# Turning the normalised rows of tiles 12 to 31 by transposing transfers

## The chip, the cores and the metric

One Trainium2 chip, all 8 cores. Each core runs the same program on its own batch of 4096 tokens of 1024 features, with no traffic between cores. The metric is the time on the device of the slowest core, in microseconds (us), as the median of several runs.

## What is computed

The reference is one transformer layer without causal mask, its attention and its mixture of experts side by side on the same normalised input. Cut to what matters:

```python
xn = _layernorm(x, axis=-1)                       # x: (8, 4096, 1024)
x = x + attn(xn, wq, wk, wv, wo) + ffn(xn, router_w, wg_r, wu_r, wd_r, wg_s, wu_s, wd_s)
# attn: rotary q and k, softmax(q k^T / 32) v, times wo
# ffn: 2 shared experts of width 512 (silu(gate) * up, times wd_s),
#      16 routed experts of width 256, the top 2 of each token, weights renormalised
```

## The kernel before, in words

The work has two blocks. **Stage S** (`phase_s`, up to about 422 us) normalises the 32 tiles of 128 tokens, turns each so that features lie on partitions, and computes the shared experts and the router. The second block (`phase_pa`) computes keys, queries and values from the turned rows, then attention and the routed experts.

The order of stage S is a list written by hand, `first_plan()`. All five engines walk the same list and each does its part of an entry. Its entries:

- ("N", g): normalise tile g. VectorE takes mean and variance of the fp32 rows in `s_x`, GpSimd the root, ACT writes the bf16 rows to `s_xr` (L335), SyncE loads the rows of tile g + 3 (L581) and stores the normalised rows to `xn_rows` (L594), from which the routed experts gather later. From tile 8 on `s_xr` has two buffers in turn, `s_xr_84` and `s_xr_85` in the listings.
- ("T", g): turn tile g. TensorE turns eight 128x128 blocks into PSUM bank 0 (L247), ACT copies them into the token tiles `xvS` (L343), where tile g takes 128 of the 512 tokens of each of eight feature chunks.
- ("R", g): the router's product of tile g (L260), the first reader of the turned rows of a tile, with a wait for its turn.
- ("GU", tt, m): gate and up products of token group tt (four tiles) and part m (L287, L291), m from 0 to 7. For m = 0 it waits for the four tiles of the group.
- ("DN", tt, j): four down products of 128 tokens in two halves (L304). ACT copies each half from PSUM to one of three buffers `s_dst` (L359), and waits for the store of three halves before; SyncE stores it to `out` (L602).
- ("F", k): sixteen products that fold the value and output weights (L272), in groups 4 and 5.
- ("RT", k): the routing tables, in the last group.

For tt from 2 to 6 one round of two parts reads, on TensorE: GU even, T, GU odd, DN of the group before, R. ACT normalises the tile of the next round at the start of DN. In group 7 nothing is turned any more. The first entries (tiles 0 to 11, groups 0 and 1) are interleaved differently; tile 12 is normalised at the end of the first two groups, directly ahead of the four down entries of group 0, which follow each other. GpSimd loads weights with conversion to bf16 (L554, L563, L569), released by gate products.

```python
p.append(("N", g + 1))    # m odd, ahead of GU(tt, m)
p.append(("GU", tt, m))
p.append(("T", g))        # m even
p.append(("DN", tt - 1, m // 2))   # m odd
p.append(("R", g))        # m odd
```

Of the kernel before, what the change touches and what calls it, by code (L numbers as in the profile page):

```python
# [20 lines left out]
NCH = 8  # L21
# [64 lines left out]
def build():  # L86
# [96 lines left out]
    def phase_s():  # L183
# [39 lines left out]
        s_stat, s_pow, s_norm = sem(st, "s_stat"), sem(st, "s_pow"), sem(st, "s_norm")  # L223
        s_tp, s_tev = sem(st, "s_turn"), sem(st, "s_tev")
        s_b1, s_b1e = sem(st, "s_b1"), sem(st, "s_b1e")
# [8 lines left out]
        NB1 = len(b1_no)  # L234

        def tensor(pe):
            pe.wait_ge(s_c, 32)
            for p in plan:
                if p[0] == "T":
                    g = p[1]  # L240
# [10 lines left out]
                elif p[0] == "R":  # L251
                    g, n = p[1], b1_no[p]
                    if g == 0:
                        pe.wait_ge(s_c2, 16)
                    pe.wait_ge(s_tev, g + 1)
                    if n:
# [19 lines left out]
                elif p[0] == "GU":  # L276
# [3 lines left out]
                    if m == 0:  # L280
                        pe.wait_ge(s_tev, 4 * tt + 4)
                    if tt == 0:
# [42 lines left out]
        def scalar(act):  # L325
            act.wait_ge(s_c, 32)
            act.activation(small[:, 60:61], cst[:, C_ZERO:C_ZERO + 1], AF.Tanh)
            for p in plan:
                if p[0] == "N":
                    g = p[1]  # L330
                    act.wait_ge(s_pow, g + 1)
                    if g >= 10:
                        act.wait_ge(s_tp, g - 1)
                        act.wait_ge(s_xst[xrb(g)], 16 * (g // 2 - 4))
                    act.activation(xr[xrb(g)][:, :], xs[xb(g)][:, :], AF.Identity,  # L335
                                   bias=stat[g % 3][:, 17:18], scale=stat[g % 3][:, 16:17]
                                   ).then_inc(s_norm, 1)
                elif p[0] == "T":
                    g = p[1]
# [25 lines left out]
        def vector(dve):  # L365
# [26 lines left out]
            def route(k):  # L392
                own.hold()
                if k == 0:

                    dve.wait_ge(s_norm, NTOK)
                    dve.wait_ge(s_tp, NTOK)
                    dve.wait_ge(s_xst[8], 16 * 12)
# [180 lines left out]
        def sync(sp):  # L579
# [8 lines left out]
            for p in plan:  # L588
                if p[0] == "N":
                    g = p[1]  # L590
                    sp.wait_ge(s_norm, g + 1)
                    if 8 <= g + 3 < NTOK:
                        load(g + 3)
                    sp.dma_start(xn_d[g * 128:g * 128 + 128, :], xr[xrb(g)][:, :]  # L594
                                 ).then_inc(s_xst[xrb(g)], 16)
                elif p[0] == "DN":
                    tt, j = p[1:]
                    for h in range(2):
                        d = 8 * tt + 2 * j + h
                        sp.wait_ge(s_dne, d + 1)  # L600
                        r = tt * 512 + j * 128
                        sp.dma_start(out_d[r:r + 128, h * 512:h * 512 + 512], dst[d % 3][:, :]  # L602
                                     ).then_inc(s_st[d % 3], 16)
# [537 lines left out]
```

## Time and profile before

| | us |
|---|---|
| median of 3 runs | 1978.97 (1978.53 to 1979.95) |
| the profiled execution, its own time | 1981.98 |
| its span, on the slowest core | 1980.4 |
| spans of the 8 cores | 1966.7 to 1980.4 |
| TensorE busy in the span | 1920.0 (97%) |
| VectorE, ACT, GpSimd busy | 849.1, 525.0, 522.2 |
| mean granted TensorE clock, by core | 0.993 to 0.996 |

The profile is of one execution, of its slowest core. The time of a run is the span and what lies around it, 1.6 us here. Busy shares are means over stages with different limits; a matrix product's end is modelled, so two products in a row overlap slightly in the listings and the distance from start to start is what one costs. PE is TensorE, PEld its loading of weights, DVE VectorE, POOL GpSimd, SP SyncE.

### The profile page before, as it was taken

Reading aid. Unit: us, or ns where it says so; the run is one execution under the profiler, and the core shown is the slowest. Engines: PE = TensorE matmul, PEld = TensorE weight load, DVE = VectorE, ACT = ScalarE, POOL = GpSimd, SP = SyncE. Lnnn points to the kernel's source line nnn. Section 1 sums busy time; section 2 is a strip of 40 time slices with the busy share of each in tenths; the row PEclk is TensorE's granted clock in tenths of the full one; section 3 lists DMA queues with packets and bytes.
Section 4 is the critical chain, followed back from the end, with each engine's and each line's share of the span. In section 5 each row is a group of like instructions: output and inputs, shape, how many; then the busy total and the mean of one; then the engine's idle time right before and its main releaser. Section 6 shows DMA issues by size and latency. Waiting matters only on the chain.

```text
span 1980.4 us, 31513 instructions; the slowest of 8 cores (1966.7 to 1980.4 us)
## 1 busy us (share of the span) xinstructions
PE 1920.0 (97%) x10634; PEld 933.1 (47%) x10634; DVE 849.1 (43%) x1779; ACT 525.0 (27%) x833; POOL 522.2 (26%) x541
## 2 busy tenths in 40 slices
PE   4999999999999999999999999999999999999997
PEld 2444444444444444545444454444444444454543
DVE  3524344547777774333333333333333333333332
ACT  4333333221111112223223223222322232232220
POOL 3111001112222102333333333333333333333310
PEclk9999999999999999999999999999999999999999
DMA  9657324543344336768866877777887867755432
GB/s 227 129 147 178 107 86 112 100 142 99 99 107 107 104 92 137 138 119 139 147 124 128 158 146 142 131 146 125 147 155 141 157 109 153 130 106 102 80 70 43
DMA packets 121963, 247.94 MB, mean 125 GB/s; under 512 B 58160, under 2 KB 58448, under 8 KB 117680
## 3 DMA queue, kind: packets, MB, share of 16 engines
q0 software_dynamic: 55472, 145.04, 43.8%
q1 hardware_dynamic: 66336, 100.87, 17.1%
q8 instruction: 92, 1.51, 0.3%
q14 instruction: 63, 0.52, 0.1%
HBM read 367.08 MB, written 92.68 MB: 232 GB/s over the span
## 4 chain that ended last, share of the span: by engine, by line
PE 72%; DMA 2%; DVE 1%; another core or an unknown queue 1%; issue 1%; POOL 0%; DVEq 0%; ACT 0%; ACTq 0%; POOLq 0%
PE pall L767 21%; PE pall L794 20%; PE pall L652 11%; PE pall L830 7%; PE pall L637 5%; PE pall L778 3%; PE pall L819 2%; PE pall L812 2%; PE pall L838 2%; DMA a_wd<-wdr,widxS 1%; DMA out<-a_y,tablS 1%; PE pall L847 0%; DMA out<-a_o 0%; DVE a_sc L903 0%
## 5 line engine op out<-in xcount | busy, mean ns | idle before, releaser
L767 PE MATMUL pall<-xvS,a_pt 128*128 128x512 bf16 x2048 | 485.2, 380 | 10.7 <-DVE a_pt L932 10.3
L767 PEld LDWEIGHTS pall<-xvS,a_pt 128*128 128x128 bf16 x2048 | 199.0, 98 | 255.5 <-issue 21.1
L903 DVE TENSOR_SCALAR_CACHE_REDUCE a_sc<-pall 128x512 f32<-128x512 f32 x256 | 176.9, 691 | 320.4 <-PE pall L794 251.8
L794 PE MATMUL pall<-kallS,q_first 128*128 128x512 bf16 x1024 | 241.1, 379 | 3.9 <-DVE p_qst L691 2.6
L794 PE MATMUL pall<-kallS,a_q 128*128 128x512 bf16 x1024 | 241.9, 379 | 0.0
L932 DVE COPY a_pt<-pall 128x512 bf16<-128x512 bf16 x256 | 108.4, 424 | 276.7 <-PE pall L778 250.7
L874 ACT COPY a_y<-pall 128x512 f32<-128x512 f32 x79 | 46.2, 585 | 478.6 <-PE pall L812 406.8
L859 ACT ACTIVATE a_pr<-a_sc,smallS 128x1024 bf16<-128x1024 f32 x128 | 145.9, 1143 | 59.8 <-DVE smallS L909 57.4
L1012 POOL DMA_INDIRECT out<-a_y,tablS x79 | 127.9, 1619 | 127.2 <-DMA out<-a_o 62.8
L969 POOL DMA_INDIRECT a_xg<-xn_rows,tablS x79 | 78.1, 989 | 294.3 <-PE pall L819 186.8
L830 PE MATMUL pall<-a_wgu,a_xgt 128*128 128x512 bf16 x632 | 149.3, 379 | 0.0
L794 PEld LDWEIGHTS pall<-kallS,q_first 128*128 128x128 bf16 x1024 | 96.6, 98 | 106.4 <-issue 5.2
L974 POOL DMA_INDIRECT a_wgu<-wgu,widxS x79 | 79.4, 1005 | 249.9 <-PE pall L830 240.3
L794 PEld LDWEIGHTS pall<-kallS,a_q 128*128 128x128 bf16 x1024 | 96.5, 98 | 100.1
L287 PE MATMUL pall<-xvS,s_wg 128*128 128x512 bf16 x512 | 123.9, 386 | 2.4 <-ACT xvS L343 2.2
L291 PE MATMUL pall<-xvS,s_wu 128*128 128x512 bf16 x512 | 121.0, 379 | 0.0
L304 PE MATMUL pall<-s_wd,s_hs 128*128 128x512 bf16 x512 | 116.8, 383 | 3.0 <-ACT s_dst L359 2.9
L652 PE MATMUL pall<-xvS,wkS 128*128 128x512 bf16 x512 | 115.7, 379 | 3.4 <-PEq L164 3.4
L697 POOL DMA_INDIRECT slots<-recS,sidxS x64 | 67.1, 1049 | 189.1 <-PE pall L652 177.0
L652 PE MATMUL pall<-xvS,wqS 128*128 128x512 bf16 x512 | 115.7, 379 | 0.0
L637 PE MATMUL pall<-wvoS,xvS 128*128 128x512 bf16 x512 | 115.6, 379 | 0.0
L685 DVE TENSOR_TENSOR p_rot<-pall,p_tab 128x1024 f32<-128x1024 f32 x64 | 78.4, 1225 | 82.4 <-DMA q_rows<-p_qst 48.3
(129 smaller groups left out, 1957.2 us busy)
## 6 DMA issues: line engine op xcount, KB each, us to landing
p_tab<-tab SPq DMA_DIRECT2D x32, 768.0 KB, 4.9
s_x<-x SPq DMA_DIRECT2D x32, 512.0 KB, 6.5
out<-s_dst SPq DMA_DIRECT2D x64, 256.0 KB, 3.1
a_o<-x SPq DMA_DIRECT2D x32, 512.0 KB
out<-a_o POOLq DMA_DIRECT2D x32, 512.0 KB
xn_rows<-s_xr SPq DMA_DIRECT2D x32, 256.0 KB, 6.4
q_rows<-p_qst SPq DMA_DIRECT2D x64, 128.0 KB
q_first<-q_rows SPq DMA_DIRECT2D x16, 256.0 KB
```

What stands on the lines that cost most here:

```text
L287: mm = pe.matmul(bank(b), wg[:, m * 1024 + c * 128:m * 1024 + c * 128 + 128], xnt(tt, c), start=(c == 0), stop=(c == NCH - 1))
L291: mm = pe.matmul(bank(b + 1), wu[:, m * 1024 + c * 128:m * 1024 + c * 128 + 128], xnt(tt, c), start=(c == 0), stop=(c == NCH - 1))
L304: mm = pe.matmul(bank(6 + h), hs[tt % 2][:, m * 512 + j * 128:m * 512 + j * 128 + 128], wd[:, m * 1024 + h * 512:m * 1024 + h * 512 + 512] ...
L637: mm = pe.matmul(bank(4 + h), xnt(tt, d)[:, c * 128:c * 128 + 128], wvo[:, d * D + h * 512:d * D + h * 512 + 512], start=(d == 0), stop=(d ...
L652: mm = pe.matmul(bank(pairs[u % 3][half]), w[:, d * D + col:d * D + col + 128], xnt(tt, d), start=(d == 0), stop=(d == NCH - 1))
L767: mm = pe.matmul(bank(4 + h), pt[k % 3][:, kc * 128:kc * 128 + 128], xv[:, o:o + 512], start=(k % 8 == 0 and kc == 0), stop=(k % 8 == 7 an ...
L794: mm = pe.matmul(bank(n % 2), qb[i % 2][:, c * 128:c * 128 + 128], kall[:, o:o + 512], start=(c == 0), stop=(c == NCH - 1))
L830: mm = pe.matmul(bank(7), xgt[:, c * 128:c * 128 + 128], wgu[t % 2][:, c * 512:(c + 1) * 512], start=(c == 0), stop=(c == NCH - 1))
L859: act.activation(pr[:, k * 1024:(k + 1) * 1024], sc[:, k * 1024:(k + 1) * 1024], AF.Exp, bias=nmx[i % 2], accum_out=lp[i % 2][:, k:k + 1]) ...
L903: dve.tensor_scalar(sc[:, s * 512:(s + 1) * 512], bank(n % 2), SCALE, None, ALU.mult, ALU.max, accum_out=mx[:, s:s + 1]).then_inc(s_se, 1)
L932: dve.tensor_copy(pt[k % 3][:, :], bank16(2 + k % 2)[:, 0:512]).then_inc(s_te, 1)
L1012: gp.indirect_dma_start(out_d, bass.IndirectOffsetOnAxis(ap=row_of[:, t - 1, 0:1], axis=0), yb[(t - 1) % 2][:, :], None, compute_op=ALU.ad ...
```

## The change

`GD = 12` divides the tiles. For tiles below 12 everything stays. For tiles 12 to 31 TensorE and ACT skip the entry T; SyncE issues, in its part of N, a transposing transfer from `s_xr` into the same place in `xvS`, behind the load of tile g + 3 and ahead of the store of the normalised rows, with two semaphores in turn. `wait_turned` replaces the waits for the ACT copy: in R, in GU for m = 0 (now for the last two tiles of the group), in ACT's normalisation (the buffer of two tiles before must be read out) and in VectorE ahead of the routing tables.

```diff
--- before.py
+++ after.py
@@ -221,7 +221,9 @@
         s_w = sems(st, "s_wgu", NCH)
         s_wd, s_wv, s_wo, s_kq = sem(st, "s_wdl"), sem(st, "s_wvl"), sem(st, "s_wol"), sem(st, "s_kql")
         s_stat, s_pow, s_norm = sem(st, "s_stat"), sem(st, "s_pow"), sem(st, "s_norm")
-        s_tp, s_tev = sem(st, "s_turn"), sem(st, "s_tev")
+        s_tp, s_tev, s_xt = sem(st, "s_turn"), sem(st, "s_tev"), sems(st, "s_xt", 2)
+
+        GD = 12
         s_b1, s_b1e = sem(st, "s_b1"), sem(st, "s_b1e")
         s_g, s_u, s_th, s_h = sem(st, "s_gate"), sem(st, "s_up"), sem(st, "s_tanh"), sem(st, "s_h")
         s_dn, s_dne, s_st = sem(st, "s_dn"), sem(st, "s_dne"), sems(st, "s_store", 3)
@@ -233,10 +235,16 @@
         b1_no = {p: i for i, p in enumerate([p for p in plan if p[0] in "RF"])}
         NB1 = len(b1_no)
 
+        def wait_turned(eng, g):
+            if g < GD:
+                eng.wait_ge(s_tev, g + 1)
+            else:
+                eng.wait_ge(s_xt[g % 2], 16 * ((g - GD) // 2 + 1))
+
         def tensor(pe):
             pe.wait_ge(s_c, 32)
             for p in plan:
-                if p[0] == "T":
+                if p[0] == "T" and p[1] < GD:
                     g = p[1]
 
                     b = (0, 4, 5, 6)[g] if g < 4 else 0
@@ -252,7 +260,7 @@
                     g, n = p[1], b1_no[p]
                     if g == 0:
                         pe.wait_ge(s_c2, 16)
-                    pe.wait_ge(s_tev, g + 1)
+                    wait_turned(pe, g)
                     if n:
                         pe.wait_ge(s_b1e, n)
                     for c in range(NCH):
@@ -278,7 +286,8 @@
                     q = gu_no[p[1:]]
                     b = 2 + 2 * (q % 2)
                     if m == 0:
-                        pe.wait_ge(s_tev, 4 * tt + 4)
+                        wait_turned(pe, 4 * tt + 2)
+                        wait_turned(pe, 4 * tt + 3)
                     if tt == 0:
                         pe.wait_ge(s_w[m], 32)
                     if q >= 2:
@@ -330,12 +339,15 @@
                     g = p[1]
                     act.wait_ge(s_pow, g + 1)
                     if g >= 10:
-                        act.wait_ge(s_tp, g - 1)
+                        if g - 2 < GD:
+                            act.wait_ge(s_tp, g - 1)
+                        else:
+                            wait_turned(act, g - 2)
                         act.wait_ge(s_xst[xrb(g)], 16 * (g // 2 - 4))
                     act.activation(xr[xrb(g)][:, :], xs[xb(g)][:, :], AF.Identity,
                                    bias=stat[g % 3][:, 17:18], scale=stat[g % 3][:, 16:17]
                                    ).then_inc(s_norm, 1)
-                elif p[0] == "T":
+                elif p[0] == "T" and p[1] < GD:
                     g = p[1]
                     b = (0, 4, 5, 6)[g] if g < 4 else 0
                     o = (g // 4 + 1) * 4096
@@ -394,7 +406,8 @@
                 if k == 0:
 
                     dve.wait_ge(s_norm, NTOK)
-                    dve.wait_ge(s_tp, NTOK)
+                    wait_turned(dve, NTOK - 2)
+                    wait_turned(dve, NTOK - 1)
                     dve.wait_ge(s_xst[8], 16 * 12)
                     dve.wait_ge(s_xst[9], 16 * 12)
                     best(lg, m1, v32[0][:, :])
@@ -591,6 +604,12 @@
                     sp.wait_ge(s_norm, g + 1)
                     if 8 <= g + 3 < NTOK:
                         load(g + 3)
+                    if g >= GD:
+                        o = (g // 4 + 1) * 4096
+                        sp.dma_start_transpose(
+                            xv[:, o:o + 4096].rearrange("p (c t) -> p c t", c=NCH)[
+                                :, :, (g % 4) * 128:(g % 4) * 128 + 128], xr[xrb(g)][:, :]
+                            ).then_inc(s_xt[g % 2], 16)
                     sp.dma_start(xn_d[g * 128:g * 128 + 128, :], xr[xrb(g)][:, :]
                                  ).then_inc(s_xst[xrb(g)], 16)
                 elif p[0] == "DN":
```

On TensorE, group 2 of stage S, behind the down products of group 0. `s_hs_61` and `s_hs_62` are the hidden rows of even and odd groups, L247 is the turn. Before:

```order
L304 MATMUL pall<-s_wd,s_hs_61 128x512 x32
L287 MATMUL pall<-xvS,s_wg 128x512 x8
L291 MATMUL pall<-xvS,s_wu 128x512 x8
L247 MATMUL pall<-squaresS,s_xr_84 128x128 x8
L287 MATMUL pall<-xvS,s_wg 128x512 x8
L291 MATMUL pall<-xvS,s_wu 128x512 x8
L304 MATMUL pall<-s_wd,s_hs_62 128x512 x16
L260 MATMUL pall<-rwS,xvS 128x16 x8
```

And in the changed program, whose lines are numbered anew (the gate product is L296, up L300, down L313, the router's L268):

```order
L313 MATMUL pall<-s_wd,s_hs_61 128x512 x32
L296 MATMUL pall<-xvS,s_wg 128x512 x8
L300 MATMUL pall<-xvS,s_wu 128x512 x8
L296 MATMUL pall<-xvS,s_wg 128x512 x8
L300 MATMUL pall<-xvS,s_wu 128x512 x8
L313 MATMUL pall<-s_wd,s_hs_62 128x512 x16
L268 MATMUL pall<-rwS,xvS 128x16 x8
```

The turn between the two pairs of gate and up products is gone, and the rest follows in the same order.

On SyncE, from the entry N of tile 12 through the eight stores of the first down entries to tile 13. Before:

```order
L581 DMA s_x_73<-x 128x1024
L594 DMA xn_rows<-s_xr_84 128x1024
L602 DMA out<-s_dst_88 128x512
L602 DMA out<-s_dst_89 128x512
L602 DMA out<-s_dst_90 128x512
L602 DMA out<-s_dst_88 128x512
L602 DMA out<-s_dst_89 128x512
L602 DMA out<-s_dst_90 128x512
L602 DMA out<-s_dst_88 128x512
L602 DMA out<-s_dst_89 128x512
L581 DMA s_x_74<-x 128x1024
L594 DMA xn_rows<-s_xr_85 128x1024
```

And in the changed program:

```order
L594 DMA s_x_73<-x 128x1024
L609 DMA_TRANSPOSE xvS<-s_xr_84 128x8x128
L613 DMA xn_rows<-s_xr_84 128x1024
L621 DMA out<-s_dst_88 128x512
L621 DMA out<-s_dst_89 128x512
L621 DMA out<-s_dst_90 128x512
L621 DMA out<-s_dst_88 128x512
L621 DMA out<-s_dst_89 128x512
L621 DMA out<-s_dst_90 128x512
L621 DMA out<-s_dst_88 128x512
L621 DMA out<-s_dst_89 128x512
L594 DMA s_x_74<-x 128x1024
```

One transposing transfer more stands between the load and the store of each tile; for tile 12 it stands ahead of the eight stores of `s_dst`.

## Rows read from the trace of the kernel before

**Rows 1.** The chain that ended last, by engine.

```profile
PE 72%; DMA 2%; DVE 1%; another core or an unknown queue 1%; issue 1%; POOL 0%; DVEq 0%; ACT 0%; ACTq 0%; POOLq 0%
```

**Rows 2.** Timeline of TensorE: start us, us, engine, line, operation; group 3, tiles 18, 19.

```profile
180.68 1.89 PE L287 MATMUL pall<-xvS,s_wg 128*128 128x512 bf16 x8
...
184.13 0.61 PE L247 MATMUL pall<-squaresS,s_xr 128*128 128x128 bf16 x8
...
184.58 1.89 PE L287 MATMUL pall<-xvS,s_wg 128*128 128x512 bf16 x8
...
188.03 3.62 PE L304 MATMUL pall<-s_wd,s_hs 128*128 128x512 bf16 x16
...
202.49 0.35 PE L260 MATMUL pall<-rwS,xvS 128*128 128x16 bf16 x8
```

**Rows 3.** Windows: stretch, us; PE, PEld, DVE, ACT, POOL busy; granted clock; DMA share; GB/s.

```profile
103.00:105.00 2.00, 2.00 (x6) 0.73 (x5) 0.00 (x0) 0.58 (x1) 0.00 (x0) 0.50 0.93 172
...
107.00:109.00 2.00, 1.96 (x17) 0.76 (x13) 0.17 (x1) 0.28 (x1) 0.00 (x0) 1.00 0.91 350
...
160.00:204.00 44.00, 44.00 (x258) 21.36 (x257) 18.19 (x40) 18.00 (x24) 6.96 (x15) 1.00 0.71 168
...
189.50:198.00 8.50, 8.50 (x54) 4.21 (x53) 4.55 (x10) 3.24 (x5) 0.00 (x0) 1.00 0.93 216
...
450.50:457.00 6.50, 6.50 (x32) 2.95 (x31) 3.82 (x5) 1.17 (x2) 0.96 (x1) 1.00 0.66 164
```

**Rows 4.** Timeline of TensorE, group 7, where nothing is turned.

```profile
362.43 1.89 PE L287 MATMUL pall<-xvS,s_wg 128*128 128x512 bf16 x8
...
365.88 1.89 PE L287 MATMUL pall<-xvS,s_wg 128*128 128x512 bf16 x8
```

**Rows 5.** Line L247 from 114 to 425 us: count, ns min/median/max, first and last start.

```profile
L247 PE MATMUL pall<-squaresS,s_xr x160: 219/219/219, 118.1 to 355.3; 128*128 128x128 bf16 x160
```

**Rows 6.** Timeline of ACT and of SyncE's queue, tile 19.

```profile
188.24 1.24 ACT L335 ACTIVATE s_xr<-s_x,smallS 128x1024 bf16<-128x1024 f32 x1 [2.40 <-POOL smallS L539]
...
189.55 0.34 SPq L581 DMA_DIRECT2D s_x<-x  x1
...
189.94 0.42 SPq L594 DMA_DIRECT2D xn_rows<-s_xr  x1
...
190.72 0.38 SPq L602 DMA_DIRECT2D out<-s_dst  x1
```

**Rows 7.** Timeline of ACT and TensorE, tile 21, a round with weight folding.

```profile
212.36 1.24 ACT L335 ACTIVATE s_xr<-s_x,smallS 128x1024 bf16<-128x1024 f32 x1 [4.50 <-POOL smallS L539]
...
231.42 0.35 PE L260 MATMUL pall<-rwS,xvS 128*128 128x16 bf16 x8
```

**Rows 8.** Stores of L594 between 120 and 360 us: count, issue, landing.

```profile
L594 SPq DMA_DIRECT2D xn_rows<-s_xr x19: 326/423/425, 123.9 to 349.3; - x19
...
DMA to landing us min/median/max: 4.3/6.2/7.5
```

**Rows 9.** Timeline of SyncE's queue and VectorE, second block, query stores.

```profile
450.75 0.98 SPq L716 DMA_DIRECT2D q_rows<-p_qst  x2
...
456.90 1.23 DVE L685 TENSOR_TENSOR p_rot<-pall,p_tab 128x1024 f32<-128x1024 f32 x1 [2.37 <-DMA q_rows<-p_qst]
```

**Rows 10.** Loads of L581 in the first 60 us: count, issue, landing.

```profile
L581 SPq DMA_DIRECT2D s_x<-x x11: 333/483/782, 1.1 to 42.4; - x11
...
DMA to landing us min/median/max: 4.1/13.1/18.8
```

**Rows 11.** Timeline of TensorE, SyncE's queue and ACT, first down entries.

```profile
101.73 5.30 PE L304 MATMUL pall<-s_wd,s_hs 128*128 128x512 bf16 x16 [2.43 <-ACT s_dst L359]
...
102.09 13.84 SPq L602 DMA_DIRECT2D out<-s_dst  x8
...
108.72 1.22 ACT L359 COPY s_dst<-pall 128x512 f32<-128x512 f32 x2 [3.94 <-DMA out<-s_dst]
...
109.45 2.75 PE L304 MATMUL pall<-s_wd,s_hs 128*128 128x512 bf16 x12 [0.48 <-ACT s_dst L359]
```

## The prediction

> **What bounds the kernel now.** I read the chain of waits first: matrix products of TensorE hold 72% of the span and no other engine more than 2% [rows 1]. So the question is what the change takes from TensorE, and where TensorE would have to wait for what comes in its place. The timeline of TensorE shows the piece that is changed [rows 2]: in one round of stage S, gate and up products of two steps, between them one turn of eight 128x128 blocks (L247), then a down product and the small router product (L260). There is no idle time in front of any of them, and from 160 to 204 us TensorE is busy for all 44.00 us at a granted clock of 1.00 [rows 3]. So time taken out of TensorE's own list is time off the end, as long as nothing makes it wait.
>
> **What is removed.** From the start of the turn to the start of the next gate product is 184.58 - 184.13 = 0.45 us [rows 2]. The check is in the last stage, where no tile is turned: gate to next gate takes 365.88 - 362.43 = 3.45 us there [rows 4], and 184.58 - 180.68 = 3.90 us with the turn. Tiles 12 to 31 are 160 turning products at 219 ns, the first at 118.1 and the last at 355.3 us [rows 5]: 20 turns, **20 x 0.45 = 9.0 us** off the path. The 20 copies of ACT lay beside TensorE's work (nobody but the turn waited for them in this stretch), so they count nothing. The two waits that the gate product of a stage now has instead of one follow a router product that waited for the same tiles; nothing.
>
> **What is added: the deadline in a round.** SyncE gets 20 transposing transfers of 256 KB, each behind the load of x and ahead of the store of the normalised rows. I read when tile 19 is ready and when it is wanted [rows 6]: ACT starts to normalise at 188.24 and ends at 189.48, SyncE issues the load at 189.55 and the store at 189.94, and this is where the new transfer goes. Its first reader is the router product at 202.49 [rows 2], 0.45 us sooner once the turn is gone. It has 202.49 - 0.45 - 189.94 = **12.1 us** to land. That holds for tiles 13 to 19 and 29 to 31; in the two stages with weight folding a round is longer: tile 21 is normalised from 212.36 and read at 231.42 [rows 7]; its transfer can be issued at 212.36 + 1.24 + 0.46 = 214.06, as long after the end as for tile 19, so 231.42 - 0.45 - 214.06 = 16.9 us. Tile 12 has more still, since its router product comes after the burst of down products.
>
> No transposing transfer is in this trace, so landing is bounded by others. Stores of the same tile, same bytes and same queue land in 4.3 to 7.5 us, median 6.2 [rows 8]. A pair of query stores, 256 KB in pieces of 256 bytes, was issued at 450.75 behind a table load and let DVE go on at 456.90: 6.2 us, with 0.98 us for both issues [rows 9]. The longest landing of any x load, with the DMA engines full at the start of the kernel, is 18.8 us [rows 10]. In a round of stage S the DMA engines are busy from 189.5 to 198.0 at a share of 0.93 [rows 3]: 7.9 us of a round of 10.6. How much is added to that? At least 262 KB at the rate of full engines, 350 GB/s at a share of 0.91 or 385 GB/s [rows 3]: 0.68 us. At most what the small pieces cost: 0.66 x 6.5 = 4.3 us of engines' time for table and query stores, less 786 KB / 385 GB/s = 2.0 for the table, leaves 2.3 us [rows 3]. I take 1.5, the middle, because source rows are cut as the query stores' are, but nothing goes to memory outside the core. Then the transfer lands at about 7.5 + 1.5 = 9 us, under 12.1, and 7.9 + 1.5 = 9.4 us of engines' time fit a round of 10.6. The steady rounds keep the whole 9.0 us. If this cover goes, the router product is late first, and every product after it.
>
> A rule speaks against this. The Trainium skill (VectorE: DVE Perf Modes, The three transpose paths) gives 1309 ns for a 128x128 block of bf16 by DMA; my estimate from that page is 8 x 1.3 = 10.5 us of transfer for one tile if its blocks go one by one, and with it the deadline would be missed. The page DMA: Bandwidth & Descriptors of the Trainium skill (Latency and other measured facts) has 261 GB/s for such transfers when the middle dimension isn't contiguous, by which a tile would be 1.0 us and the sum 9.0 - 1.0 = 8.0. No row here shows either. The first is a rival below.
>
> **What is added: the burst.** Tile 12's transfer stands elsewhere: in front of the eight output stores of the first down products. There the buffers are three, so ACT's fourth copy waits for the first store to land. That store was issued at 102.09 and its landing let ACT copy at 108.72, and TensorE stood 0.48 us before 109.45 for it [rows 11]. The DMA engines were full between (shares of 0.93 and 0.91) [rows 3], so whatever they are given ahead of this store moves 108.72 and 109.45 by as much: **1.5 us lost**, between 0.68 and 2.3. Another cost hangs on it. TensorE stood 2.43 us before 101.73, and behind it the granted clock was 0.50 (1.2 GHz) from 103 to 105 [rows 3], so 16 down products took 5.30 us [rows 11] and not 3.62 [rows 2]: 1.7 us. The new stop would be 0.48 + 1.5 = 2.0 us, shorter than that; I take no second fall, but with 2.3 us it would be 2.8 and the 1.7 us are due. So this place costs 1.5, from 0.68 to 2.3 + 1.7 = 4.0 us.
>
> In the other rounds the same shift meets slack: of the two output stores of a round the first is issued at 190.72, its buffer is refilled after the next round's first copy, more than 11 us later, and a store of this size lands within 7.5 us [rows 6, 8]. The issue itself (0.42 us for a store, 0.98 for the pair in small pieces) delays it by a microsecond. Loads of x come three tiles ahead. Weight loads by POOL share the engines but are wanted a stage later.
>
> **Sum.** -9.0 + 1.5 = **-7.5 us**, between -8.3 and -5.0. The profiled execution took 1981.98 us (span 1980.4 and 1.6 around it), so it would be 1974.5; it lies 3.0 above the median of 1978.97, and the forecast for the median is **1971.5**, its own range 1970.5 to 1974.5.
>
> **Rivals.**
> First, *the burst takes back most of it*. If the transposing transfer does not share the engines well, the first store lands later by a whole landing of the same bytes, at the shortest 4.3 us [rows 8], and the stop is long enough for the clock to fall: 4.3 + 1.7 = 6.0 lost, 3.0 gained, 1976. For it: everything on SyncE's queue goes in order and the engines are full there. Against: 4.3 us contains latency that overlaps.
>
> Second, *the landing misses the deadline* (slower). The price starts at a landing of 12.1 us. The normalisation of a tile is released by products ahead of the previous router product, so a late tile moves its second successor, and the delay is paid once in two tiles. With 18.8 us as landing [rows 10]: 18.8 - 12.1 = 6.7 us, for 10 tiles 5 x 6.7 = 34; 18.8 - 16.9 = 1.9 us for the eight of the longer rounds, 8; the burst 18.8 - 6.6 + 1.7 = 14 (the first store landed in 6.6 us). 56 - 9 = 47 slower, 2026. It breaks even where burst and stops reach 9 us, at a landing of some 13 us. For it: 7.9 of 10.6 us of the engines are taken, and nothing here shows a transpose. Against: all stores of this size in that stretch land in 7.5 us. The Trainium skill's figure per block (VectorE: DVE Perf Modes) would make this one true, with 10.5 us more of engines' time in each round.
>
> Third, *nothing comes out*: small stops at the router product, of half a microsecond a round, which no row excludes, eat the 0.45: 1978. And that the transfer is no real transpose but a copy element by element is excluded by the instruction in the order of SyncE.
>
> **How the numbers follow.** A difference below 0.2% (4.0 us) can't be told from none here. Forecast 0.64, all of it faster by more than that. First rival 0.14, of it 0.12 within and 0.02 slower. Third rival 0.03, within. Second rival 0.19, slower, about 0.05 of it below 1995. So faster 0.64, same 0.15, slower 0.21. The range is 1968.5 to 1995: below, 8.3 us of gain and the spread of the runs; above, it must reach into the second rival until 0.14 there and some 0.03 at the low end are left out.
>
> **What would show it.** Right: no products of turning after tile 11, 10.6 us for a round in place of 11.0, TensorE without idle time from 115 us to the end of stage S, the transposing transfers landing in 6 to 10 us, and a stop of about 2 us at the fourth down copy with the clock as before. Wrong: idle time of TensorE in front of the router products released by the transfers, a granted clock under 1.00 after 120 us, ACT waiting for output stores in the rounds, or a landing over 12 us. A first store that is late by more than 2.3 us is the first rival.

## The result, and the profile after

| | before | changed |
|---|---|---|
| median of 6 runs each, us | 1979.50 (1978.53 to 1985.02) | 1972.67 (1969.82 to 1973.75) |
| ratio, 95% interval | | 0.996 (0.9947 to 0.9973) |
| the profiled execution, its span | 1981.98, 1980.4 | 1973.75, 1972.2 |
| spans of the 8 cores, their mean | 1966.7 to 1980.4, 1974.8 | 1959.0 to 1972.2, 1965.7 |

The change is faster by 6.8 us as a difference of medians, by the interval of the ratio 5.3 to 10.5; the forecast was 7.5 and 1971.5. Ratios here and below compare undisturbed runs alone, so in some comparisons the two medians stand otherwise to each other than the ratio says.

The page of the changed kernel, core 1: span, busy times, chain, queue of SyncE.

```profile
span 1972.2 us, 31142 instructions; the slowest of 8 cores (1959.0 to 1972.2 us)
...
PE 1913.9 (97%) x10474; PEld 925.4 (47%) x10474; DVE 847.9 (43%) x1779; ACT 502.9 (25%) x813; POOL 520.3 (26%) x541
...
PE 71%; DMA 3%; DVE 3%; issue 1%; SPq 0%; DVEq 0%; POOL 0%; ACTq 0%; POOLq 0%
...
q1 hardware_dynamic: 87456, 106.12, 19.4%
```

TensorE still holds the chain, with 71% for 72% [rows 1]. The share of DMA rose from 2 to 3%, a first hint that something now waits for transfers.

The timeline of TensorE on core 1, a round of group 2 and two router products that waited.

```profile
129.46 1.89 PE L296 MATMUL pall<-xvS,s_wg 128*128 128x512 bf16 x8
...
162.24 0.34 PE L268 MATMUL pall<-rwS,xvS 128*128 128x16 bf16 x8 [1.14 <-DMA xvS<-s_xr]
...
184.54 0.35 PE L268 MATMUL pall<-rwS,xvS 128*128 128x16 bf16 x8 [0.88 <-DMA xvS<-s_xr]
```

No turn stands in the list. The next round's first gate product starts at 140.02, so this round took 10.56 us; 10.6 was forecast. But two router products stood still for a transposing transfer, which the prediction named as the sign of its slower rival. The lines of waits of the same core, 120 to 425 us (total, times, longest):

```profile
ACT s_dst L371 <- DMA out<-s_dst: 20.0, 5, 6.9
...
PE pall L268 <- DMA xvS<-s_xr: 3.6, 3, 1.6
...
PE pall L280 <- DMA s_wo<-wo: 1.7, 1, 1.7
```

On core 5 TensorE has no wait at all from the start of group 2 to the second block. The transposing transfers of both cores, line L609, first core 1, then core 5: issue ns min/median/max, and landing.

```profile
L609 SPq DMA_TRANSPOSE xvS<-s_xr x16: 1215/1436/6756, 128.2 to 318.8; - x16
...
DMA to landing us min/median/max: 4.6/8.0/12.7
...
L609 SPq DMA_TRANSPOSE xvS<-s_xr x17: 1215/1227/2132, 125.9 to 322.1; - x17
...
DMA to landing us min/median/max: 4.9/6.1/7.7
```

On core 5 they land as the plain stores did [rows 8]; on core 1 the longest, 12.7 us, is past the deadline of 12.1. The medians of the six cores 2 to 7 in this view are 5.6 to 6.4 us. SyncE's queue of core 1 shows it in its issues too:

```profile
172.80 0.34 SPq L594 DMA_DIRECT2D s_x<-x  x1
173.19 6.76 SPq L609 DMA_TRANSPOSE xvS<-s_xr  x1
180.00 0.56 SPq L613 DMA_DIRECT2D xn_rows<-s_xr  x1
180.65 0.94 SPq L621 DMA_DIRECT2D out<-s_dst  x2
```

Here the issue alone held the queue for 6.76 us. The output stores behind it were issued late and also landed late (the seven issued from 165 to 200 us took 5.3 to 11.9 us, median 8.8), and ACT waited for `s_dst`. The windows of groups 2 and 3 (PE, PEld, DVE, ACT, POOL busy, granted clock, DMA share, GB/s), core 1 and core 5 of the changed kernel:

```profile
126.00:200.00 74.00, 71.96 (x381) 32.94 (x380) 29.51 (x65) 23.19 (x35) 12.57 (x27) 1.00 1.00 176
...
126.00:200.00 74.00, 74.00 (x394) 34.32 (x393) 31.45 (x71) 23.72 (x36) 12.62 (x27) 1.00 0.91 200
```

and core 5 before:

```profile
126.00:200.00 74.00, 74.00 (x433) 35.82 (x432) 29.49 (x64) 30.52 (x41) 12.84 (x28) 1.00 0.68 157
```

On core 5 the DMA engines went from 0.68 to 0.91 and TensorE stayed busy for all 74.00 us; on core 1 they are at 1.00 and TensorE lost 2.04 us. The DMA share adds up the time of the packets over 16 engines. It can pass 1.00 (further down), so packets overlap in it, and it is time in flight, not bytes: core 1 moved 176 GB/s at 1.00, core 5 200 GB/s at 0.91. The same packets took longer on core 1: over the whole run, 87456 packets of SyncE's queue have 19.4% of 1972.2 us there and 18.9% of 1959.0 us on core 5.

**The place of each microsecond.** Two marks on TensorE of every core split the time: the start of group 2 (the first gate product behind the first down entries) and the start of the second block (its first key product). Means over 8 cores:

| us | start of group 2 | start of second block | stretch between | from there to the end |
|---|---|---|---|---|
| before | 117.95 | 429.01 | 311.06 | 1545.8 |
| changed | 118.62 | 422.23 | 303.60 | 1543.5 |

By core, the stretch in the changed kernel is 307.3 and 308.4 on cores 0 and 1 and 302.0 to 302.6 on the other six. 311.06 - 9.0 = 302.1: six cores have the whole gain, two have lost 5.2 and 6.3 of it. The rest of the program, which the change does not touch, scatters by more than that from core to core (before: 1541 to 1555), and the start of group 2 from 114.6 to 121.6 us. So the effects of 1 or 2 us are read from these marks; the time of the slowest core can't show them.

**The burst.** Core 1 of the changed kernel, TensorE, SyncE and ACT at the first down entries:

```profile
101.47 1.33 SPq L609 DMA_TRANSPOSE xvS<-s_xr  x1
...
101.63 3.61 PE L313 MATMUL pall<-s_wd,s_hs 128*128 128x512 bf16 x16 [2.43 <-ACT s_dst L371]
...
103.51 16.68 SPq L621 DMA_DIRECT2D out<-s_dst  x8
...
110.09 0.58 ACT L371 COPY s_dst<-pall 128x512 f32<-128x512 f32 x1 [5.89 <-DMA out<-s_dst]
...
110.82 8.24 PE L313 MATMUL pall<-s_wd,s_hs 128*128 128x512 bf16 x24 [3.65 <-ACT s_dst L371]
```

The stop of 0.48 us [rows 11] is 3.65 here (5.16 on core 7 itself), and the window 110.80 to 118.80 has a granted clock of 0.63 behind it. Read against core 7 alone, that looks like the first rival. But core 7 before had the shortest stop of its eight cores. Core 2 before, at the same place:

```profile
114.06 7.66 PE L304 MATMUL pall<-s_wd,s_hs 128*128 128x512 bf16 x24 [5.22 <-ACT s_dst L359]
```

Core 6 before has 5.86 us there. All stops of TensorE for the copies into `s_dst` come to 2.9 (core 7) to 8.3 us before, mean 5.6, and to 3.9 to 7.8 in the changed kernel, mean 6.0.

### The profile page after: what moved, and what is told of

It is laid out like the page before. It is cut to its first block, busy times and chain, and to the rows that moved or that the text cites. A ratio compares the mean times of both kernels' runs of the same rounds, so it can differ in the third digit from the quotient of the medians.

```text
span 1972.2 us, 31142 instructions; the slowest of 8 cores (1959.0 to 1972.2 us)
## 1 busy us (share of the span) xinstructions
PE 1913.9 (97%) x10474; PEld 925.4 (47%) x10474; DVE 847.9 (43%) x1779; ACT 502.9 (25%) x813; POOL 520.3 (26%) x541
## 3 DMA queue, kind: packets, MB, share of 16 engines
q1 hardware_dynamic: 87456, 106.12, 19.4%
## 4 chain that ended last, share of the span: by engine, by line
PE 71%; DMA 3%; DVE 3%; issue 1%; SPq 0%; DVEq 0%; POOL 0%; ACTq 0%; POOLq 0%
PE pall L813 23%; PE pall L786 23%; PE pall L671 7%; PE pall L849 7%; PE pall L656 3%; DMA q_rows<-p_qst 3%; PE pall L797 3%; PE pall L838 2%; PE pall L831 2%; PE pall L857 2%; DVE p_rot L704 1%; DVE p_rot L708 1%; DVE p_qst L706 1%; DVE p_qst L710 1%; PE pall L866 0%
## 5 line engine op out<-in xcount | busy, mean ns | idle before, releaser
L296 PE MATMUL pall<-xvS,s_wg 128*128 128x512 bf16 x512 | 124.0, 386 | 2.4 <-ACT xvS L355 2.2
L313 PE MATMUL pall<-s_wd,s_hs 128*128 128x512 bf16 x512 | 118.0, 386 | 6.2 <-ACT s_dst L371 6.1
L300 PE MATMUL pall<-xvS,s_wu 128*128 128x512 bf16 x512 | 121.2, 380 | 0.0
L519 DVE SCALAR_TENSOR_TENSOR s_th<-s_th,pall 128x512 f32<-128x512 f32 x64 | 43.9, 686 | 170.4 <-ACT s_th L363 169.7
```

The source lines that it names most:

```text
L296: mm = pe.matmul(bank(b), wg[:, m * 1024 + c * 128:m * 1024 + c * 128 + 128], xnt(tt, c), start=(c == 0), stop=(c == NCH - 1))
L300: mm = pe.matmul(bank(b + 1), wu[:, m * 1024 + c * 128:m * 1024 + c * 128 + 128], xnt(tt, c), start=(c == 0), stop=(c == NCH - 1))
L313: mm = pe.matmul(bank(6 + h), hs[tt % 2][:, m * 512 + j * 128:m * 512 + j * 128 + 128], wd[:, m * 1024 + h * 512:m * 1024 + h * 512 + 512] ...
```

## The experiments

The marks below (start of group 2, start of the second block, the stretch between) are means over 8 cores. Each expectation names its own theory A and rival B. The first question was where the change loses part of its 9.0 us: in the burst of down products, in the rounds, or nowhere, since the burst's stop is there anyway. Each edit is shown in its main lines, against the kernel that the text names.

### What the turns are worth: e1_no_turns

The kernel before, without the turning products of tiles 12 to 31 and without transfers; ACT's copies stay, without their wait, so the turned rows of these tiles are not computed.

```diff
-                if p[0] == "T":
+                if p[0] == "T" and p[1] >= 12:
+                    pass
+                elif p[0] == "T":
```

> The kernel before, with TensorE's turning products left out for tiles 12 to 31 and nothing in their place: ACT copies what lies in the PSUM bank, so the turned rows of these tiles are not computed. No transposing transfer. I read the start of the second block (first key product) as a mean over the 8 cores: 429.0 us before, 422.2 with the change. Theory A (the turns are worth 0.45 us each wherever they stand, and the change loses a part of that to its transfers): 429.0 - 9.0 = 420.0 us, and 1970.5 us in all, 2 us ahead of the change. Rival B (the transfers are free, and the change already has all there is): 422.2 us, the time of the change.

Measured: 1975.24 against 1982.36, ratio 0.9975 (0.9944 to 1.0005), which settles nothing. The marks do: 118.21, stretch 302.28, so the second block starts at 420.5, near the 420.0 of theory A and not at rival B's 422.2. Without any transfer the stretch is what cores 2 to 7 of the changed kernel have (302.0 to 302.6). The turns are worth 311.06 - 302.28 = 8.8 us, and the transfers cost these cores nothing.

### Transposing or only copying: e2_plain_copies

The changed kernel with plain copies, which do not transpose.

```diff
-                        sp.dma_start_transpose(
+                        sp.dma_start(
...
-                                :, :, (g % 4) * 128:(g % 4) * 128 + 128], xr[xrb(g)][:, :]
+                                :, :, (g % 4) * 128:(g % 4) * 128 + 128],
+                            xr[xrb(g)][:, :].rearrange("p (c t) -> p c t", c=NCH)
```

> The changed kernel with a plain copy in place of each transposing transfer: same source, same destination, same bytes, same place in the queue, but the rows are not transposed. Theory A (what costs is the transposing: 2.2 us of engines' time a tile where plain rows would take 0.7): landing with a median near 6 us and none over 9, no stop at a router product on any core, start of the second block at 420.5 to 421, some 1.5 us ahead of the change. Rival B (any 256 KB in this place of the queue cost the same, since they only wait behind the load of x): landing and stops as in the changed kernel, up to 12.7 us and 2 to 4 us of stops on two cores, start at 422.2.

Measured: 1973.23, ratio 0.9952 (0.9939 to 0.9966); start of group 2 at 119.32, stretch 302.39. Core 1, its transfers and its window:

```profile
L609 SPq DMA_DIRECT2D xvS<-s_xr x17: 599/600/600, 130.0 to 326.2; - x17
...
DMA to landing us min/median/max: 4.4/6.1/7.6
```

```profile
126.00:200.00 74.00, 74.00 (x394) 34.31 (x393) 31.50 (x71) 23.67 (x35) 13.11 (x28) 1.00 0.81 193
```

A plain copy of the same bytes lands in the same time (median 5.7 to 6.8 us over the cores; transposing 5.6 to 6.4 on cores 2 to 7 of the changed kernel). What the transposing costs is issue, 1.22 for 0.60 us, and some of the engines: shares of 0.75 to 0.87 in this window over the cores, against 0.84 to 0.92 on those six. No router product waited. Theory A had this, but two of its figures were missed: a landing of 9.1 us on core 2, where none over 9 was expected, and a start of the second block at 421.7 for 420.5 to 421. Cores 0 and 1 lost nothing here, but they were 5.7 us apart and no pair closer than 1.8, where in the changed kernel they were 0.19 apart (below); so this run does not show that the transposing costs them their time.

### Transfers without their gain: e3_both

The kernel before with its turns, and besides them the transposing transfers of tiles 12 to 25 (14 of the 20), into columns of `wvo` that nobody reads yet. There the eight blocks of a tile lie side by side, not 512 columns apart.

> The kernel before with its turns, and besides them the transposing transfers of tiles 12 to 25 into columns that nothing reads: their cost alone, without the gain. Theory A (they cost through the DMA engines: in the burst of down products, and where a round is crowded): start of the second block 1.5 to 3 us later than before, 430.5 to 432, all of it before 125 us but for single stops of ACT at output stores; 1981 us in all. Rival B (the transfers hide completely): 429.0 and 1979.5.

Measured: 1981.98, ratio 1.0008 (0.9997 to 1.0019); start of group 2 at 117.25, stretch 311.31. The second block starts at 428.6, which is rival B's 429.0 and not theory A's 430.5 to 432. The rounds hide the transfers with the turns in place as well, so on cores like these the rounds do not pay. The start of group 2 is not later, but over these eight cores it has a standard deviation of 3.1 us, so this run excludes a cost of 3 us for the burst and not one of 1.

### Without tile 12's transfer: e4_from_13

```diff
-        GD = 12
+        GD = 13
```

> The changed kernel with tile 12 turned on TensorE as before, so that no transposing transfer stands ahead of the eight output stores of the first down products. Theory A (that one transfer costs 1.5 to 4 us there): the stops of TensorE for ACT's copies fall back to those of the kernel before, start of the second block 1 to 3 us sooner than the change in spite of one turn more (0.45), 420 to 421. Rival B (the stores wait for other traffic anyway, the transfer adds nothing): 422.2 + 0.45 = 422.7.

Measured: 1973.48, ratio 0.9956 (0.9941 to 0.9971); 118.00, stretch 302.60, with one turn more. The second block starts at 420.6, as theory A said, but not for its reason: the stops for copies into `s_dst` come to 5.3 us in the mean (5.6 before, 6.0 in the changed kernel), and the gain over 422.23 is mostly in the stretch, where no core lost over 0.8 us.

### The change once more: e5_repeat

> The changed kernel once more, for its trace alone. In its first trace cores 0 and 1 needed 5.3 and 6.4 us more than the other six between the start of group 2 and the second block, with transfers landing after up to 12.7 us. Theory A (the two share something that was disturbed in that execution, and the transfers only left less room for it): another pair or none is late this time. Rival B (these two cores are always short of room with this change): cores 0 and 1 again, by 4 to 7 us.

One execution, 1980.6 beside 1986.08 for the kernel before on that chip; 119.80, stretch 302.15. No core stopped for a transfer, the longest landing was 10.4 us. With it fell the idea that cores 0 and 1 are late by their nature. What was different: in the changed kernel's profile, cores 0 and 1 started group 2 at 119.09 and 118.90, 0.19 us apart; here no pair 2k, 2k+1 was closer than 1.05. Theory A from here on: two cores of such a pair that walk the stretch **in step** have their bursts of transfers at the same moments and share something that is then full. Each mark counts from the first instruction of its own core. The traces have no clock in common, so that the cores of a pair start together is assumed here and below, and not shown.

### The transfer ahead of the load: e6_transfer_first

```diff
-                    if 8 <= g + 3 < NTOK:
-                        load(g + 3)
                     if g >= GD:
...
+                    if 8 <= g + 3 < NTOK:
+                        load(g + 3)
```

> The changed kernel with each transposing transfer issued ahead of the load of x of its tile, not behind it. Theory A (512 KB of load stand ahead of it on each engine): median landing from 6 to about 4.5 us, the longest under 9, no stop at a router product; where no core is disturbed nothing else changes, second block at 421 to 422, time equal to the change or 0.5 us less. Rival B (landing is set by the transposing itself): landing as before.

Measured: 1985.76 against 1986.08, ratio 0.9974 (0.9954 to 0.9994); 119.28, stretch 303.17. The shortest landing fell from 4.3 to 3.0 us, but the medians stayed at 5.1 to 6.9 us over the cores, where theory A had 4.5, and the longest was 10.8. Cores 2 and 3, 0.29 us apart, lost 5.3 and 1.8 us all the same: the order on the queue is no cure. On core 2 TensorE stood 2.0 us for `s_hs` and 1.5 us for the weights `wo`, and only 0.4 for a transposing transfer.

### The first output stores ahead of other transfers: e7_late_12

The changed kernel, with the load of tile 15 and the store of tile 12's rows behind the eight stores of `s_dst`.

```diff
-                    if 8 <= g + 3 < NTOK:
+                    if 8 <= g + 3 < NTOK and g != 12:
                         load(g + 3)
...
+                    if tt == 0 and j == 3:
+                        load(15)
+                        sp.dma_start(xn_d[12 * 128:13 * 128, :], xr[xrb(12)][:, :]
+                                     ).then_inc(s_xst[xrb(12)], 16)
```

> The changed kernel with 768 KB moved out of the way of the burst: the load of tile 15 and the store of the normalised rows of tile 12 are issued behind the eight output stores, the transposing transfer of tile 12 stays ahead of them. Theory A (the stops of the burst are made by everything that stands ahead of the first store, the change's transfer being the least of it): first store lands some 2 us sooner, stops of TensorE for ACT's copies from 6.0 to 3 us as a mean over cores, start of group 2 from 118.6 to 115.5, time 2 to 3 us less. Rival B (the first store waits for the store's own path or for the weights of GpSimd): start of group 2 at 118 to 119.

Measured: 1975.05 against 1986.08, ratio 0.9946 (0.993 to 0.9962). Core 7, TensorE, its transfers, its window:

```profile
102.06 5.30 PE L313 MATMUL pall<-s_wd,s_hs 128*128 128x512 bf16 x16 [2.44 <-ACT s_dst L371]
...
107.40 7.28 PE L313 MATMUL pall<-s_wd,s_hs 128*128 128x512 bf16 x32
```

```profile
L609 SPq DMA_TRANSPOSE xvS<-s_xr x17: 1215/1216/5427, 123.8 to 322.7; - x17
...
DMA to landing us min/median/max: 4.5/6.7/12.6
```

```profile
126.00:200.00 74.00, 73.10 (x381) 33.38 (x379) 30.81 (x69) 22.69 (x34) 12.62 (x27) 1.00 1.07 191
```

The second stop is gone on this core and 0.26 to 1.63 us on the others (all stops 3.0 us in the mean, as theory A had it), and group 2 starts at 114.68, with the cores close together, from 113.6 to 115.8. That brought the price: three pairs stand 0.28 to 0.98 us apart, all shares are 0.97 to 1.07, and the odd cores lose 0.8 to 3.1 us. Stretch 303.02.

### Tiles 8 to 11 too: e8_all_from_8

Both edits above, the transfer first and the late load and store, and `GD = 8`.

> Both of these edits, and the transfers from tile 8 on instead of 12: four turns less. Theory A: 4 x 0.45 = 1.8 us ahead of group 2, the burst's 3 us, together 4.5 to 5 us less than the change: 1968. Rival B (tiles 8 to 11 are turned where the DMA engines load weights, so that landings come late, up to 10 us and more): stops at the router products of tiles 8 to 11 eat the 1.8 us, 1970 or more.

Measured: ratio 0.9942 (0.9922 to 0.9961), medians 1995.17 and 1986.08; 115.87, stretch 303.53. The 1.8 us of four more turns did not come, and neither theory A nor rival B had the reason: 115.87 stands against 114.68. Without the turns in between, group 1 waits for VectorE: on every core TensorE stood 1.8 us for `s_hs` (core 1: 1.2 in front of gate products and 0.6 in front of down products), against 0.2 in e7_late_12. No router product of tiles 8 to 11 waited for a transfer. Cores 6 and 7, 0.26 us apart, lost 5.5 and 4.7 us, 2.9 us of it on each in waits for `wo`.

### The same deferral on the kernel before: e9_before_late_12

> The kernel before, turns and all, with the load of tile 15 and the store of the rows of tile 12 issued behind the eight output stores. Theory A (the burst is a matter of what stands ahead of the first store, and has little to do with the change): start of group 2 from 118 to 114.5 as a mean over the cores, the stretch from there to the second block 311.1 as before, time 2 to 3 us less than before. Rival B (the burst got better in the changed kernel only because its transfer was there): start of group 2 at 118.

Measured: 1976.71 against 1981.68, ratio 0.9972 (0.9961 to 0.9983); 113.74, stretch 311.1. Core 1, TensorE, with no stop before it:

```profile
108.14 7.07 PE L304 MATMUL pall<-s_wd,s_hs 128*128 128x512 bf16 x32
```

The load and the row store ahead of the first output stores cost the kernel before 117.95 - 113.74 = 4.2 us in the mean start of group 2, and by the ratio 5.5 us of time. The stop was there anyway, as theory A said.

### Weight loads out of the crowded stretch: e10_early_wo

e7_late_12, with the eight loads of `wo` in group 1 in place of group 3.

```diff
-                    elif tt in (2, 3):
+                    elif tt == 1:
+
+                        gp.wait_ge(s_g, q)
+                        gp.wait_ge(s_norm, 8)
+                        for k in range(2 * m - 8, 2 * m - 6):
+                            gp.dma_start(wo[:, k * D:(k + 1) * D], wo_d[:, k * D:(k + 1) * D]).then_inc(s_wo, 16)
+                    elif tt == 2:
```

> The kernel with the late load and store of tile 12 once more, and GpSimd's eight loads of wo in the second half of group 1 in place of group 3. Theory A (late transfers come where the two cores of a pair are in the same place of the program at once, which drives the share of the DMA engines in groups 2 and 3 from 0.9 to over 1.0; less load ends it): stops at router products and on wo gone in group 3, group 2 still crowded, the stretch from group 2 to the second block under 302.5 on most cores also where a pair is less than 1 us apart, time 0.5 to 1 us less than with the late load and store alone. Rival B (what is late is not due to load): 302 to 305 as there.

Measured: 1972.37 against 1981.68, ratio 0.9936 (0.9915 to 0.9957), the lowest of all, though its interval overlaps that of e7_late_12; by this ratio 12.7 us under 1979.50. Core 1, TensorE, its transfers, its window:

```profile
105.91 7.21 PE L313 MATMUL pall<-s_wd,s_hs 128*128 128x512 bf16 x32
```

```profile
L614 SPq DMA_TRANSPOSE xvS<-s_xr x18: 1215/1216/1972, 122.2 to 329.3; - x18
...
DMA to landing us min/median/max: 4.6/5.1/7.3
```

```profile
126.00:200.00 74.00, 74.00 (x394) 34.27 (x392) 31.48 (x70) 23.76 (x36) 8.06 (x19) 1.00 0.72 174
```

The share is 0.72 to 0.82 over the cores where the changed kernel had 0.84 and more, and the stretch 302.0 to 302.3 on all cores. No pair stood under 1.3 us apart, so it isn't shown that this keeps two cores in step from loss.

### Two more looks: e11_late_12_plain and e12_late_12_repeat

The first is e7_late_12 with plain copies, the second e7_late_12 once more.

> The kernel with the late load and store of tile 12, with plain copies in place of the transposing transfers (rows of tiles 12 to 31 not transposed), one look: the cores are in step again, pairs about 1 us apart or less. Theory A (a transposing transfer takes 2.2 us of the engines' time, a plain one less): DMA share from 126 to 200 us under 0.95 where it was 0.97 to 1.07, no core over 302.5 us from group 2 to the second block. Rival B (two cores in step are late with any transfer of 256 KB): shares of 1.0 and 1 to 3 us lost on some cores as before.

> The changed kernel with the late load and store of tile 12 once more, for its trace alone. In its first trace the cores stood closely together (start of group 2 between 113.6 and 115.8 us), every odd core lost 0.8 to 3.1 us between there and the second block, the most in the pair 6 and 7, 0.3 us apart, and the even ones nothing over 0.3. Theory A (two cores of a pair that walk groups 2 and 3 less than about 1 us apart crowd each other's transfers): losses only in pairs less than 1.2 us apart, none in pairs over 2 us apart. Rival B (odd cores, or one chip's bad cores, are late by nature): losses on the same cores whatever the distance.

e11_late_12_plain measured 1966.49 (one execution), stretch 302.3, shares 0.83 to 0.87, no pair under 1.2 us apart, so the question stays open for plain copies. e12_late_12_repeat measured 1972.09 (one execution), 115.37, stretch 302.27, with no loss on any core over 2 us from its partner but 0.4 us on core 0, as its theory A had it.

The profiles with transposing transfers in place of turns, but for e10, together; loss over 302.1 us (302.4 in e4, over the other cores before) on the even and the odd core:

| profile, pair | apart, us | DMA share | loss, us |
|---|---|---|---|
| changed, 0/1 | 0.19 | 1.02, 1.00 | 5.2, 6.3 |
| e6, 2/3 | 0.29 | 0.97, 1.00 | 5.3, 1.8 |
| e6, 4/5 | 0.04 | 0.97, 1.00 | 0.9, 0 |
| e7, 6/7 | 0.28 | 1.02, 1.07 | 0.2, 3.1 |
| e7, 4/5 | 0.54 | 1.01, 1.05 | 0, 1.9 |
| e7, 2/3 | 0.98 | 1.00, 1.05 | 0, 0.8 |
| e7, 0/1 | 1.08 | 0.97, 1.06 | 0.1, 1.3 |
| e8, 6/7 | 0.26 | 1.08, 1.07 | 5.5, 4.7 |
| e12, 6/7 | 0.97 | 0.99, 0.99 | 0.4, 0 |
| e12, 2/3 | 1.19 | 1.01, 1.01 | 0.8, 0.2 |
| e5, 6/7 | 1.05 | 0.92, 0.94 | 0, 0 |
| the other pairs of these and of e4 | over 1.1 | 0.84 to 1.01 | 0 to 0.8 |
| before, 0/1 | 0.02 | 0.76, 0.77 | 0, 0 |

Every loss over 0.8 us is in a pair under 1.1 us apart, and all over 3.1 us under 0.3. Closeness is not enough: one pair 0.04 apart lost 0.9, and before, with turns and fewer transfers, 0.02 apart cost nothing. Closeness to a core of another pair cost nothing either: cores 2 and 6 of the changed kernel stood 0.17 us apart with shares of 0.91 and 0.92, and in e5 cores 1, 3 and 4 within 0.2 us. The limit of 1.1 us was read off this table afterwards, and no run puts two cores in step on purpose, so that being in step is the cause is a well supported reading and not a shown one. In e6, e8 and e12 even cores lost as well, which speaks against the rival that odd cores come second by their place. What a pair shares was not shown.

## Why the prediction was right, and where it missed

**The turns, 9.0 us: right.** 8.8 without turns or transfers, and 311.06 - 302.1 on the cores that kept step with nobody; a round took 10.56 us.

**The landing, 9 us against a deadline of 12.1: right in what it decides, pessimistic in size.** Medians on cores 2 to 7 are 5.6 to 6.4 us, near the stores [rows 8], the row that stood nearest. The 1309 ns for a 128x128 block of the Trainium skill (VectorE: DVE Perf Modes, The three transpose paths) does not add up over the blocks of a tile here: the estimate of 10.5 us from it would have been longer than any median landing, 8.0 on core 1 included.

**The engines' time, 1.5 us of 0.68 to 2.3: too small.** By the two pages, (0.194 x 1972.2 - 0.171 x 1980.4) / 20 = 2.2 us a transfer, the before value from the page's row `q1 hardware_dynamic: 66336, 100.87, 17.1%`. But that sets the crowded core 1 against core 7, whose row was the highest before. On core 5 the rows are `q1 hardware_dynamic: 66336, 100.87, 16.8%` before and `q1 hardware_dynamic: 87456, 106.12, 18.9%` changed: (0.189 x 1959.0 - 0.168 x 1980.3) / 20 = 1.9 us. The estimate of 1.0 us a tile from the Trainium skill's 261 GB/s (DMA: Bandwidth & Descriptors, Latency and other measured facts) is short of this too. With 1.9 in place of 1.5, a round's 7.9 us became 9.8 of 10.6.

**The rounds: the step that missed.** The step "The steady rounds keep the whole 9.0 us" failed on one pair. It holds on the six cores that were in step with no partner; on cores 0 and 1 landing reached 12.7 us and they gave back 5.2 and 6.3. That is the second rival in small, with its sign (stops before router products) and its deadline. Two more terms put at nothing failed on these cores. "Weight loads by POOL share the engines but are wanted a stage later": TensorE waited for `wo` for 2.3 us on core 0 and 1.7 on core 1, beside 2.2 and 3.6 at router products. "In the other rounds the same shift meets slack": ACT waited 20.0 us for output stores on core 1. The loss fell on core 1, the slowest of the execution: without its 6.3 us, core 7 would have ended last, at 1969.6, so it cost this execution 2.6 us.

**The burst, 1.5 us: mis-sized in what it stood on, and not settled.** It was read on core 7, whose stop of 0.48 us was the least of eight; less the first stop of 2.4, the other seven stood 1.9 to 5.9 us before the change too, and the 24 products behind it took 7.03 us on core 1 and 7.66 on core 2, where 24 x 3.62 / 16 = 5.4 is full clock [rows 2]. "I take no second fall" failed as well, and as little because of the change: before, every stop of 2.70 us or more at this place had a slower clock behind it (six of eight cores), in the changed kernel every one of 2.26 us or more (seven of eight); only the stops of 0.48, 1.85 and 1.44 us had none. What tile 12's transfer adds is small against the scatter. With it ahead of the stores, 32 cores (changed, e3, e5, e6) start group 2 at 118.74; without, 24 cores (before, e1, e4) at 118.05: 0.7 us, with a standard error of 0.7 (from the scatter of 2.6 us over cores). Where the other two transfers are out of the way, 24 cores with it (e7, e12, and e10 with its weight loads moved) stand at 114.98 and 8 without (e9) at 113.74: 1.2, error about 0.5. So about 1 us, which 1.5 is not far from. Neither the first rival's 6.0 nor the bound of 4.0 came.

**The sum.** On the mean of the cores, the second block starts 429.01 - 422.23 = 6.8 us earlier: 9.0 for the turns, less 0.7 at the burst, less 303.60 - 302.1 = 1.5 in the stretch, of which (5.2 + 6.3) / 8 = 1.4 on the pair in step. The forecast had 9.0 - 1.5. Its total came near partly by luck: the loss in the rounds, taken as nothing, stands in for a burst that came out at 0.7 and not 1.5 in these means (standard error 0.7). The rest of the fall of the mean span, 9.1 - 6.8 = 2.3 us, lies in the second block, which is unchanged, and is within its scatter.

The other steps stood: the 20 copies of ACT and the double wait cost nothing to lose or gain, and on the six cores out of step ACT waited for no output store while transfers ran. The third rival, half a microsecond in every round, is excluded by 74.00 busy of 74.00 us on core 5.

## What to carry to other kernels

A transfer in place of engine work was free here only while the DMA engines had room: add its time on the engines (here 1.9 us) to the share in the round, and where the sum comes near the round (here 9.8 of 10.6 us), expect landing and issue to grow on some cores, and other transfers, weights among them, to come late too. Read a stop of a microsecond on all cores before a term is built on it; one core's row can be the least of eight. And a row of transfers ahead of the store that a buffer of three waits for was worth more (4.2 us, e9) than half the change itself: put the store that somebody waits for first.

## What the runs showed of the hardware

- A transposing transfer of 256 KB within the core's memory lands as a plain copy of the same shapes does (medians 5.6 to 6.4 and 5.7 to 6.8 us) and issues in 1.22 for 0.60 us. With the engines full its issue took up to 6.76 us and held the queue.
- Two cores 2k and 2k+1 within 0.3 us of each other, each by its own start, had shares of 0.97 to 1.08, landings up to 12.7 us and losses up to 6.3 us, where the other cores of the changed kernel had 0.84 to 0.92 and lost at most 0.6 us. Two cores of different pairs 0.17 us apart lost nothing.
- One mark scatters by 7 us over the cores of one execution (114.6 to 121.6), with the stops (2.9 to 8.3 us in all) and the granted clock behind them (0.50 on core 7; 0.63 on core 1 of the changed kernel).
